# Logit weights on GpSimd and ScalarE instead of VectorE, in the counting stage of a graph-attention kernel

## The edit

The products of a unit are made by one GpSimd instruction of 128 x 768 elements, into one of two buffers; ScalarE sums each head's 192 columns with a copy that accumulates. ScalarE does one unit after each of the first 36 count stores, and VectorE keeps only one-hots and additions, in one loop.

```diff
@@ buffers
-("wjunk", [P, 2, C], F32)
+("wjunk", [P, HEADS, C], BF16)
+("wprod", [P, 2, D], F32)        # beside the one-hots
@@ GpSimd, after clearing the counts
+            g.wait_ge(s_oh, 1)
+            for n in range(2 * LAYERS * KT):
+                l, k, sd = n // (2 * KT), n // 2 % KT, n % 2
+                if n % (2 * KT) == 0:
+                    g.wait_ge(s_wt if l == 2 else s_w[(l + 1) % 2], 16)
+                    g.wait_ge(s_aB, 32 * (l + 1))
+                if n >= 2:
+                    g.wait_ge(s_wu, n - 1)
+                Wk = Wt if l == 2 else W[(l + 1) % 2]
+                g.tensor_tensor(wprod[:, n % 2, :], Wk[:, k, :], aB[:, sd, :], ALU.mult).then_inc(s_wp, 1)
@@ ScalarE
+            def logit_weights(n):
+                l, k, sd = n // (2 * KT), n // 2 % KT, n % 2
+                act.wait_ge(s_wp, n + 1)
+                if n >= 1:
+                    act.wait_ge(s_wu, n)
+                for h in range(HEADS):
+                    col = l * 2 * HEADS + sd * HEADS + h
+                    ins = act.activation(wjunk[:, h, :], wprod[:, n % 2, h * C:(h + 1) * C], ACT.Copy,
+                                         accum_out=wa[:, k, col:col + 1])
+                ins.then_inc(s_wu, 1)
+                if n % (2 * KT) == 2 * KT - 1:
+                    act.wait_ge(s_wu, n + 1)
+                    act.sem_inc(s_wa, 1)
             for i in range(COUNT_H):
-                count_store(2 * i)
-                h_store(H_FIRST + i)
-                count_store(2 * i + 1)
+                for g in (2 * i, 2 * i + 1):
+                    count_store(g)
+                    if g < 2 * LAYERS * KT:
+                        logit_weights(g)
+                    if g == 2 * i:
+                        h_store(H_FIRST + i)
@@ VectorE
-            def logit_weights(l, k, sd):
-                Wk = Wt if l == 2 else W[(l + 1) % 2]
-                ...
-                for h in range(HEADS):
-                    col = l * 2 * HEADS + sd * HEADS + h
-                    v.tensor_tensor_reduce(wjunk[:, h % 2, :], Wk[:, k, h * C:(h + 1) * C], aB[:, sd, h * C:(h + 1) * C],
-                                           1.0, 0.0, ALU.mult, ALU.add, wa[:, k, col:col + 1]).then_inc(s_wj, 1)
-                ...
-            for seg in range(NG // 4):
-                with v.Fori(seg * 2, seg * 2 + 2) as i:
-                    onehots(1, i * 2 + 1)
-                    add_counts(0, i * 2)
-                    onehots(0, i * 2 + 2)
-                    add_counts(1, i * 2 + 1)
-                while len(pending) > 2 * LAYERS * KT * (NG // 4 - 1 - seg) // (NG // 4):
-                    logit_weights(*pending.pop(0))
+            with v.Fori(0, NG // 2 - 1) as i:
+                onehots(1, i * 2 + 1)
+                add_counts(0, i * 2)
+                onehots(0, i * 2 + 2)
+                add_counts(1, i * 2 + 1)
```

More of the change, by code:

```diff
@@ L176, in gnn_moe @@
         region("region_c",
-               [("aB", [P, 2, D], F32), ("wa", [P, KT, 2 * HEADS_ALL], F32), ("wjunk", [P, 2, C], F32),
+               [("aB", [P, 2, D], F32), ("wa", [P, KT, 2 * HEADS_ALL], F32), ("wjunk", [P, HEADS, C], BF16),
                 ("one_row", [T, ET], F16), ("local1", [T, ET], F32), ("other1", [T, ET], F32), ("slot1", [T, ET], F32),
@@ L190, in gnn_moe @@
                   [(f"oh_src{i}", [P, T], F16) for i in range(2 * GROUP)]
-                  + [(f"oh_dst{i}", [P, CW], F16) for i in range(2 * GROUP)]))],
+                  + [(f"oh_dst{i}", [P, CW], F16) for i in range(2 * GROUP)]
+                  + [("wprod", [P, 2, D], F32)]))],
                [("tt0", [T, N], F32), ("tt1", [T, N], F32), ("ex0", [T, N], F32), ("ex1", [T, N], F32),
@@ L213, in gnn_moe @@
         oh_src, oh_dst = ([tensors[f"{k}{i}"] for i in range(2 * GROUP)] for k in ("oh_src", "oh_dst"))
-        (aB, wa, wjunk, sumx, nmean, sumsq, ve, mhalf, rstd, sjunk, srcI, dstI, key, other1, bucket, local1, inb, cum,
+        (aB, wa, wprod, wjunk, sumx, nmean, sumsq, ve, mhalf, rstd, sjunk, srcI, dstI, key, other1, bucket, local1, inb, cum,
          one_row, tot16, cols, colsI, tmpj, pos, posI, slot1, tile1, gbF, gbI, sorted_, UVr, den, rs) = (
-            tensors[k] for k in ("aB", "wa", "wjunk", "sumx", "nmean", "sumsq", "ve", "mhalf", "rstd", "sjunk", "srcI",
+            tensors[k] for k in ("aB", "wa", "wprod", "wjunk", "sumx", "nmean", "sumsq", "ve", "mhalf", "rstd", "sjunk", "srcI",
                                  "dstI", "key", "other1", "bucket", "local1", "inb", "cum", "one_row", "tot16", "cols",
@@ L261, in gnn_moe @@
             "x1_banks", "x1T_stored"))
-        s_h, s_he, s_wj, s_wa, s_lr, s_lre, s_lc = (sem(n) for n in (
-            "h_banks", "h_evacuated", "logit_weight_column", "wa_ready", "logit_row_banks", "logit_rows_stored",
+        s_h, s_he, s_wp, s_wu, s_wa, s_lr, s_lre, s_lc = (sem(n) for n in (
+            "h_banks", "h_evacuated", "logit_weight_products", "logit_weight_products_summed", "wa_ready", "logit_row_banks", "logit_rows_stored",
             "logit_columns"))
@@ L1110, in _ @@
             link(v.tensor_copy(sorted_[:, :].rearrange("p (i n) -> p i n", i=2), PS[:, 4:6, 0:ST]))
-            wcols = [0]
-            def logit_weights(l, k, sd):
-                Wk = Wt if l == 2 else W[(l + 1) % 2]
-                if k == 0 and sd == 0:
-                    v.wait_ge(s_wt if l == 2 else s_w[(l + 1) % 2], 16)
-                    v.wait_ge(s_aB, 32 * (l + 1))
-                for h in range(HEADS):
-                    col = l * 2 * HEADS + sd * HEADS + h
-                    v.tensor_tensor_reduce(wjunk[:, h % 2, :], Wk[:, k, h * C:(h + 1) * C], aB[:, sd, h * C:(h + 1) * C],
-                                           1.0, 0.0, ALU.mult, ALU.add, wa[:, k, col:col + 1]).then_inc(s_wj, 1)
[L1124 to L1129, removed]
             def onehots(par, n):
@@ L1149, in _ @@
             onehots(0, 0)
-            pending = [(l, k, sd) for l in range(LAYERS) for k in range(KT) for sd in range(2)]
-            for seg in range(NG // 4):
-                with v.Fori(seg * 2, seg * 2 + 2) as i:
-                    onehots(1, i * 2 + 1)
-                    add_counts(0, i * 2)
-                    onehots(0, i * 2 + 2)
-                    add_counts(1, i * 2 + 1)
-                while len(pending) > 2 * LAYERS * KT * (NG // 4 - 1 - seg) // (NG // 4):
-                    logit_weights(*pending.pop(0))
+            with v.Fori(0, NG // 2 - 1) as i:
[3 more added lines that the diff above has]
+                add_counts(1, i * 2 + 1)
             onehots(1, NG - 1)
```

## The computation

```python
N, D, H, C = 1250, 768, 4, 192
def gat_conv(x, src, dst, W, a_src, a_dst, b):
    h = (x @ W).reshape(N, H, C)
    as_n = (h * a_src).sum(-1)          # logits of the source and of the
    ad_n = (h * a_dst).sum(-1)          # destination, per node and head
    e = leaky_relu(as_n[src] + ad_n[dst], 0.2)
    m = segment_max(e, dst)
    p = exp(e - m[dst])
    alpha = p / (segment_sum(p, dst)[dst] + 1e-16)
    return segment_sum(alpha[:, :, None] * h[src], dst).reshape(N, H * C) + b
x1 = relu(layernorm(x) @ W_ah + b_ah)
xs = [relu(gat_conv(x1, src, dst, W[l], a_src[l], a_dst[l], b[l])) for l in range(3)]
```

## The kernel as it stood

| what | value |
|---|---|
| TensorE busy, 295 to 320 us | 23.60 of 25 us, clock 1.00 of full speed |
| VectorE busy, same stretch | 22.58 of 25 us |
| ScalarE busy, same stretch | 8.28 of 25 us |
| GpSimd busy, same stretch | 0 |
| multiply-and-sum, 128 x 192 float32 (L1122) | 354 ns + 83 ns to read the sum, x144 |
| ScalarE copy with a sum, 125 x 768 float32 (L822) | 843 ns + 186 ns to read the sum, x10 |
| ScalarE count store, 125 x 1251 (L854) | 1216 ns, x50 |
| load of W, 2304 KB, issue to landing | 10.5 us |

### Its profile

One profiled execution on the slowest core, in us unless ns is written; L12 is line 12 of the kernel. 1 busy time (PEld: TensorE's weight loads), 2 busy tenths in 40 slices (PEclk: granted clock), 3 DMA queues, 4 the chain that ended last, 5 costly groups with the idle time before them and its releaser, 6 DMA issues.

```text
span 1489.8 us, 20048 instructions
## 1 busy us (share of the span) xinstructions
PE 1307.8 (88%) x7017; PEld 1097.1 (74%) x7017; DVE 1098.4 (74%) x2456; ACT 506.9 (34%) x799; POOL 82.7 (6%) x90
## 2 busy tenths in 40 slices
PE   2799999999899979999999999999999967999900
PEld 1455666666455549999988999989999967999900
DVE  5699899999689799999998889865344464544323
ACT  6200233333111115454545554562111114554400
POOL 2300000000000000000000000000000002111041
PEclk9999999999999999999999999999999978999955
DMA  5300004021032431223231824124333327666255
GB/s 149 108 1 0 16 22 170 26 78 49 13 109 88 147 97 42 65 76 121 74 122 42 306 70 141 67 85 113 94 94 86 91 87 200 223 201 208 78 160 181
DMA packets 100008, 152.77 MB, mean 103 GB/s; under 512 B 36804, under 2 KB 66836, under 8 KB 99920
## 3 DMA queue, kind: packets, MB, share of 16 engines
q1 hardware_dynamic: 71548, 113.75, 24.8%
q10 hardware_dynamic: 18420, 20.74, 4.4%
q0 software_dynamic: 9952, 17.11, 4.1%
HBM read 111.35 MB, written 40.18 MB: 102 GB/s over the span
## 4 chain that ended last, share of the span: by engine, by line
PE 45%; DVE 19%; DMA 4%; issue 4%; POOL 2%; ACT 1%; POOLq 0%; DVEq 0%; ACTq 0%
PE PS L656 16%; PE PS L731 13%; DVE junk L1189 9%; DVE pr L1232 4%; PE PS L765 3%; PE PS L767 3%; PE PS L766 3%; DVE tt L1224 3%; POOL gg L503 2%; DMA gg<-expert_rows,rowI 1%; DMA asB<-logit_rows 1%; PE PS L759 1%; PE PS L642 1%; DMA expert_rows<-ye 1%; PE PS L603 1%
## 5 line engine op out<-in xcount | busy, mean ns | idle before, releaser
L656 PE MATMUL PS<-hs,pr 125*125 125x193 f32 x2400 | 406.6, 330 | 21.4 <-DVE pr L1232 15.3
L656 PEld LDWEIGHTS PS<-hs,pr 125*125 125x125 f32 x2400 | 394.2, 189 | 31.1 <-issue 16.1
L563 PE MATMUL PS<-W,x1T 128*125 128x384 f32 x720 | 257.1, 485 | 1.1 <-ACT hsbuf L843 0.6
L886 ACT ACTIVATE ex<-tt,as 125x1250 f32<-125x1250 f32 x120 | 158.0, 1344 | 117.7 <-DVE tt L1224 117.7
L1232 DVE SCALAR_TENSOR_TENSOR pr<-ex,CT 125x1250 f32<-125x1250 f32 x120 | 174.4, 1454 | 15.7 <-ACT ex L886 11.9
L1224 DVE SCALAR_TENSOR_TENSOR tt<-uB,as,vB 125x1250 f32<-125x1250 f32 x120 | 181.3, 1512 | 0.0
L563 PEld LDWEIGHTS PS<-W,x1T 128*125 128x125 f32 x720 | 133.2, 187 | 64.2 <-ACT hsbuf L843 1.2
L1189 DVE CUSTOM_DVE_ANT_0 junk<-asB,NEG 125x1250 bf16<-125x1250 f32 x120 | 168.3, 1453 | 12.6 <-DMA asB<-logit_rows 12.4
L580 PE MATMUL PS<-oh_dst,oh_src 128*125 128x417 f16 x600 | 131.9, 341 | 13.2 <-DVE oh_dst L1138 13.2
L580 PEld LDWEIGHTS PS<-oh_dst,oh_src 128*125 128x125 f16 x600 | 80.8, 136 | 77.5 <-issue 25.1
L539 PE MATMUL PS<-xnT,W 128*128 128x417 f32 (+1 forms) x216 | 95.9, 532 | 15.1 <-DMA W<-in_L_gnn_W_ah_dram 15.1
(11 more groups left out here) (196 smaller groups left out, 1761.3 us busy)
## 6 DMA issues: line engine op xcount, KB each, us to landing
W1s<-in_L_ffn_W_dram SPq DMA_DIRECT2D x8, 1536.0 KB, 8.5
h_rows<-hsbuf ACTq DMA_DIRECT2D x60, 187.5 KB
hs<-h_rows SPq DMA_DIRECT2D x12, 937.5 KB
emb_t<-embT SPq DMA_DIRECT2D x6, 1875.0 KB, 13.4
EBs<-emb_t SPq DMA_DIRECT2D x60, 187.5 KB, 3.9
expert_rows<-ye ACTq DMA_DIRECT2D x24, 375.0 KB
asB<-logit_rows SPq DMA_DIRECT2D x12, 625.0 KB, 5.1
uB<-uv_rows SPq DMA_DIRECT2D x12, 625.0 KB
```

The source lines that it names most:

```text
L563: mm = pe.matmul(PS[0:T, 6 + i % 2, 0:HALF], x1T[:, k, t * T:(t + 1) * T], W[b][:, k, c * HALF:(c + 1) * HALF], start=(k == 0), stop=(k == ...
L656: mm = pe.matmul(PS[0:T, b, r * 256:r * 256 + CP], pr[u % DEPTH][:, dt * T:(dt + 1) * T], hs[head % 2][:, st, :], start=(st == 0 and r == ...
L886: act.activation(ex[u % DEPTH][:, :], tt[u % DEPTH][:, :], ACT.Exp, bias=as2[:, u:u + 1]).then_inc(s_ex, 1)
```

## Timing with the edit

The edit cost 1.2% of the run time.

The kernel after the change took 1504.11 us (median of 4 runs, 1503.3 to 1506.15), the kernel before 1488.61 us (median of 4 runs, 1483.14 to 1490.19). The ratio is 1.0116, with a 95% interval of 1.0098 to 1.0134: slower by 15.5 us.

What follows compares the result with a forecast made beforehand. In the counting stage VectorE, held up by GpSimd's products, was to set the pace in 36 groups: 36 x 4.8 + 14 x 4.08 = 230 us in place of 217, 13 us slower. Forecast 1500 us, range 1477 to 1518.

Steps and rivals of the forecast that it cites:

- bound on the gain: Counting stage: TensorE's 13.2 us idle for late one-hots is the multiply-and-sum instructions' whole cost; gain at most 13 us.
- standing still: Counting stage: VectorE's one-hots and additions stand still for about the length of each of 36 GpSimd products.
- The sizes: GpSimd product of 768 columns: two to three passes of 0.65 us, 1.3 to 1.9 us, say 1.6, all lost to VectorE.
- time per group: Counting stage: VectorE needs 3.20 + 1.6 = 4.8 us in 36 groups, more than TensorE's 4.08.
- The sum: Counting stage: 36 x 4.8 + 14 x 4.08 = 230 us in place of 217, 13 us slower.
- load wait: ScalarE's in-order wait for the second layer's weights may cost a few us.
- ScalarE fits: Counting stage: ScalarE, with 1.22 us a group for counts and four short sums beside it, should just fit.
- The rival: Counting stage: 0.65 us products fit VectorE's 0.88 us slack, 13.2 us come back, 1474 us; chance of faster 0.18.

## Looking back

### Why the prediction was right

**The main cause.** The kernel is 15.5 us slower because the one-hots that VectorE makes stand still while GpSimd runs a product: beside 33 of the 36 products one one-hot took some 1.6 us longer, such as 1.85 us in place of 0.25. With products of 8 columns and nothing else changed, the kernel took 1481.3 us instead of 1504.1. A second, smaller cause is one wait for the second layer's weights; loading them early gave back 5.7 us. With both removed the kernel took 1473.6 us, 14.7 us under the 1488.3 us of the kernel before beside it. With the weights loaded early and nearly every product doubled by one whose result no engine waits for, it took 1560.4 us against 1498.4 with single ones.

**The bound on the gain was nearly right.** The prediction read TensorE's 13.2 us of idle time for late one-hots as all that the multiply-and-sum instructions cost, though they filled VectorE for some 45 us. Without the two causes above the gain was 14.7 us, and the counting stage ended 14.8 us earlier in the trace (369.0 against 383.8 us): about 1.5 us more than the idle time showed. Busy time on VectorE was no measure of it; the idle time of the engine that it feeds was a near one.

**The standing still was right, and could be read beforehand.** In the kernel before, GpSimd clears the count table early on, and a scaling on VectorE that otherwise took 0.68 us took 4.37 us and ended 0.4 us after the clearing. The prediction carried this over to the products. The Trainium skill, SBUF — State Buffer, section "Who interferes with whom", says that GpSimd shares a pair of ports with VectorE, and that where a VectorE instruction uses both pairs at once, as it says `tensor_scalar` can, whichever of the two issues second is blocked for the whole of the other's instruction. This trace agrees for the one-hots, which are `tensor_scalar` instructions: 1.85 us in place of 0.25, with the next one starting as the product ends.

**The sizes came out close, in part by luck.** The prediction took VectorE's loss to be the whole length of a product and put that at 1.6 us, from the clearing's 0.84 ns per element and two to three passes. A product took 1.8 us alone (three in 5.36 us while VectorE was waiting), but a held one-hot lost 1.6 us, less than the product's length. So the time per group, predicted at 4.8 us, was right: a measured pair took 9.60, 4.80 a group. The sum charged 26 us for this (36 groups of 4.8 in place of 4.08 us); between full products and products of 8 columns, both with early loads, the end of the stage moved by 25.6 us (394.5 against 369.0). From that it took off 13 us where 14.8 came back, and it put the load wait, which moved the end of the stage by 7.6 us, at nothing. So the stage ended 18.4 us later where 13 was forecast, and the kernel took 1504 us where 1500 was. That these lie so close is luck in part: the gain put too low, and the stages behind this one, which got some 3 us of the loss back, made up for most of the load wait.

**The load wait was named and left unpriced.** The prediction said that ScalarE's in-order wait for the second layer's weights "may cost a few us", and had no such term in its sum. TensorE stood for 8.2 us there; loading early moved the end of the stage by 7.6 us and the time by 5.7. In the kernel before, VectorE had four groups between the last unit of one layer and the first of the next; a unit after every group leaves one, 4 to 5 us, against a load of 11 us.

**ScalarE fits, as forecast.** The four sums after a count store took about 1.4 us (at 180 us: 179.95 to 181.33), and with products of 8 columns and early loads the pairs of groups ran at 8.15 us, TensorE's own time, with all these sums in place.

**The rival fell on one number.** The strongest way to a faster kernel that the prediction named needed products of 0.65 us, one pass at the clearing's rate; VectorE's slack of 0.88 us a group would have held them. At 1.8 us, of which VectorE lost 1.6, they did not fit. The time that the rival forecast, 1474 us, is what products of 8 columns, 0.2 us each, took with early loads: 1473.6 us.

### What to carry to other kernels

Work moved from VectorE to GpSimd is not off VectorE if the two cannot run side by side: price what the GpSimd instruction holds up against VectorE's slack per round, here 1.6 us of a product of 1.8 us against 0.88 us. Look in the trace at hand for a VectorE instruction that ran long beside any GpSimd instruction; one such row forecast this loss. And when a unit of work goes into another engine's list, count the rounds that lay between a signal and the wait that depends on it: four became one, and a load that had been hidden was not hidden any more. An engine that starves can also come back slower: TensorE's granted clock was 0.50 of full speed (1.2 GHz) for 6 us behind its idle time of 8.2 us.

### What was not expected of the hardware

Not every VectorE instruction stood still. The addition of counts (two operands, 125 x 1251 int16) ran inside a product at 181.60 us in 0.80 us, its usual time, and that product took 2.61 us instead of 1.8 alone, longer by the addition's length: this reads as GpSimd giving way. Over the stage the additions took 805 ns in the mean, against 810 before. The records do not tell which of the two had begun to read first.

A GpSimd product of 8 columns took 205 ns and one of 768 columns 1.79 us alone: (1.79 - 0.205) / 760 is 2.1 ns a column, 2.5 times the 0.84 ns of clearing. The Trainium skill, GPSIMD Engine Reference, section 3.1, puts an addition of 2048 float32 elements at 4497 ns, by estimate 2.2 ns a column with all fixed costs in it; this case is close, with 1.79 us for 768 columns, 2.3 ns each.

ScalarE's sums were cheaper than their parts: 352 ns for a copy and 191 ns for reading the sum, but a new sum began every 0.34 to 0.35 us (179.95, 180.29, 180.64, 180.99), since the reading starts before the copy's record ends (180.20 against 180.30) and the next copy before the reading's does (180.29 against 180.39).
